# Reciprocal standard deviations of the token tiles on GpSimd in place of ScalarE, in an eight-core transformer-layer kernel

## What was changed

The two ScalarE instructions of each pair of tiles (logarithm, exponential) become two GpSimd instructions (add of 1e-5, power of -0.5). The conversions of the key block and of half of the value block go from ScalarE to GpSimd, that of the query block stands one tile earlier on VectorE, and two constants that ScalarE's queue loaded at the start are loaded later from GpSimd's. TensorE issues the first key block after the transposes of tile 4 and not before them, and the first query block one tile later; ScalarE takes the first key block one tile later.

```diff
-    EPSB = sb("epsb", 1, F32)
+    NEGH = sb("neg_half", 2, F32)
...
-                if t == 4:
-                    te.wait_ge(s_xt, t)
-                    for j in plan.head[0]:
-                        for i in range(plan.n_slots(jobs[j])):
-                            filler(j, i)
                 transposes(t)
...
-                if t >= 5:
+                if t >= 4:
                     if t % 4 == 0:
                         te.wait_ge(s_xt, t)
-                    for j in plan.head[t - 4]:
+                    here = plan.head[t - 4]
+                    if t == 4:
+                        here = here[:1]
+                    elif t == 5:
+                        here = plan.head[0][1:] + here
+                    for j in here:
...
-            sc.dma_start(out=EB, in_=eb_d).then_inc(s_con, 16)
-            sc.dma_start(out=ONE, in_=one_d).then_inc(s_con, 16)
-
-            def rstd(t):
-                c = t % 8
-                sc.wait_ge(s_st, 3 * (t + 2))
-                sc.activation(LNV[:, c:c + 2], MV[:, 2 * c + 1:2 * c + 4:2], AF.Ln,
-                              bias=EPSB).then_inc(s_rs, 1)
-                sc.wait_ge(s_rs, t + 1)
...
-                sc.activation(RSTD[:, c:c + 2], LNV[:, c:c + 2], AF.Exp,
-                              scale=-0.5).then_inc(s_rs, 1)
...
-            sc.wait_ge(s_ms, 2)
-            rstd(0)
             for t in range(NTT + 4):
-                if t >= 9 and t % 4 == 1:
+                if t >= 5 and t % 4 == 1:
                     first_keys(t // 4 - 1)
...
-                if t == 4:
-                    first_keys(0)
...
-                if t == 1:
-                    sc.wait_ge(s_wk_raw, 16)
-                    sc.activation(WKB[:, 0:1024], WK_RAW, AF.Copy).then_inc(s_wk_cast, 1)
-                if t == 4:
-                    sc.wait_ge(s_wv_raw, 16)
-                    sc.activation(WVB[:, 1024:2048], WV_RAW[:, 1024:2048],
-                                  AF.Copy).then_inc(s_wv_cast, 1)
...
-                if t == 3:
-                    rstd(4)
-                elif t % 2 == 0 and t != 2 and t + 2 < NTT:
-                    rstd(t + 2)
...
-                if t == 2:
+                if t == 1:
                     v.wait_ge(s_wq_raw, 16)
                     v.tensor_copy(WQB[:, 0:1024], WQ_RAW).then_inc(s_wq_cast, 1)
...
+            def rstd(t):
+                c = t % 8
+                gp.wait_ge(s_st, 3 * (t + 2))
+                gp.tensor_scalar(LNV[:, c:c + 2], MV[:, 2 * c + 1:2 * c + 4:2], 1e-5, None,
+                                 ALU.add).then_inc(s_rs, 1)
+                gp.wait_ge(s_rs, t + 1)
...
+                gp.tensor_tensor(RSTD[:, c:c + 2], LNV[:, c:c + 2], NEGH, ALU.pow).then_inc(s_rs, 1)
+
+            gp.wait_ge(s_ms, 2)
+            rstd(0)
+            rstd(2)
+            gp.wait_ge(s_wk_raw, 16)
+            gp.tensor_copy(WKB[:, 0:1024], WK_RAW).then_inc(s_wk_cast, 1)
+            rstd(4)
             load_wv(0)
-            gp.wait_ge(s_tp, 16)
+            gp.wait_ge(s_wv_raw, 16)
+            gp.tensor_copy(WVB[:, 1024:2048], WV_RAW[:, 1024:2048]).then_inc(s_wv_cast, 1)
+            for t in range(6, 18, 2):
+                rstd(t)
+            gp.dma_start(out=EB, in_=eb_d).then_inc(s_con, 16)
+            gp.dma_start(out=ONE, in_=one_d).then_inc(s_con, 16)
             gp.wait_ge(s_ms, 1)
...
             load_wk(1)
             load_wq(1)
+            for t in range(18, NTT, 2):
+                rstd(t)
             load_wk(2)
```

More of the change, by code:

```diff
@@ L733, in _ @@
             sc.dma_start(out=BQK, in_=bqk_d).then_inc(s_bqk, 16)
-            sc.dma_start(out=EB, in_=eb_d).then_inc(s_con, 16)
-            sc.dma_start(out=ONE, in_=one_d).then_inc(s_con, 16)
-            def rstd(t):
-                c = t % 8
-                sc.wait_ge(s_st, 3 * (t + 2))
-                sc.activation(LNV[:, c:c + 2], MV[:, 2 * c + 1:2 * c + 4:2], AF.Ln,
-                              bias=EPSB).then_inc(s_rs, 1)
-                sc.wait_ge(s_rs, t + 1)
-                if t >= 8:
-                    wait_normed(sc, t - 8)
-                    wait_normed(sc, t - 7)
-                sc.activation(RSTD[:, c:c + 2], LNV[:, c:c + 2], AF.Exp,
-                              scale=-0.5).then_inc(s_rs, 1)
             def normed(t):
@@ L810, in _ @@
             v.memset(BZ, 0.0).then_inc(s_ms, 1)
-            v.memset(EPSB, 1e-5).then_inc(s_ms, 1)
+            v.memset(NEGH, -0.5).then_inc(s_ms, 1)
             def stats(t):
@@ L1110, in load_wv @@
                                  ).then_inc(s_wv, 16)
-            load_wv(0)
-            gp.wait_ge(s_tp, 16)
+            def rstd(t):
[4 more added lines that the diff above has]
+                gp.wait_ge(s_rs, t + 1)
+                if t >= 8:
+                    wait_normed(gp, t - 8)
+                    wait_normed(gp, t - 7)
+                gp.tensor_tensor(RSTD[:, c:c + 2], LNV[:, c:c + 2], NEGH, ALU.pow).then_inc(s_rs, 1)
[5 more added lines that the diff above has]
+            rstd(4)
+            load_wv(0)
+            gp.wait_ge(s_wv_raw, 16)
[4 more added lines that the diff above has]
+            gp.dma_start(out=ONE, in_=one_d).then_inc(s_con, 16)
             gp.wait_ge(s_ms, 1)
```

## What the kernel has to compute

```python
def _layernorm(x, axis=-1, eps=1e-5):
    m = jnp.mean(x, axis=axis, keepdims=True)
    v = jnp.var(x, axis=axis, keepdims=True)
    return (x - m) / jnp.sqrt(v + eps)
...
    xn = _layernorm(x, axis=-1)
    x = x + _L0_attn_ref(xn, ...) + _L0_ffn_ref(xn, ...)
```

## Where the time went without the edit

| | |
|---|---|
| time, median of 3 runs | 2009.47 us (lowest 2009.42) |
| profiled execution: its time, its span | 2011.16 us, 2009.6 us |
| spans of the 8 cores | 2004.8 to 2009.6 us |
| granted TensorE clock, mean of each core | 0.998 to 1.000 |
| ScalarE busy | 1948.2 us (97% of the span) |
| TensorE busy | 1898.7 us (94%) |
| VectorE busy | 1615.9 us (80%) |
| GpSimd busy | 32.6 us (2%) |

### One profiled run, no edit

How to read it: one execution, slowest core, us unless ns; L and a number is a source line. 1 busy time by engine, 2 the same in 40 slices (tenths; PEclk the granted TensorE clock), 3 DMA queues, 4 the chain that set the end, 5 groups by cost and what they waited for, 6 DMA issues and landing times.

```text
span 2009.6 us, 48444 instructions; the slowest of 8 cores (2004.8 to 2009.6 us)
## 1 busy us (share of the span) xinstructions
PE 1898.7 (94%) x15432; PEld 761.1 (38%) x15432; DVE 1615.9 (80%) x1865; ACT 1948.2 (97%) x2139; POOL 32.6 (2%) x64
## 2 busy tenths in 40 slices
PE   4998999999999999999999999999989999999997
PEld 2543333344443333443333333345423333333322
DVE  5967877776778888888888878888877888888786
ACT  5999999999999999999999999999999999999996
POOL 0001001000000000000000000000000000000000
PEclk9999999999999999999999999999999999999999
DMA  7534012200012111002221111210002223323673
GB/s 224 169 69 64 2 33 44 51 2 2 2 25 64 58 49 44 12 2 56 64 67 51 54 64 51 56 44 2 7 1 43 91 80 106 116 85 109 208 226 136
DMA packets 65997, 132.19 MB, mean 66 GB/s; under 512 B 7776, under 2 KB 8800, under 8 KB 65504
## 3 DMA queue, kind: packets, MB, share of 16 engines
q1 hardware_dynamic: 55872, 112.75, 17.7%
q0 software_dynamic: 9312, 16.26, 5.3%
q10 hardware_dynamic: 576, 0.09, 0.0%
HBM read 99.19 MB, written 46.14 MB: 72 GB/s over the span
## 4 chain that ended last, share of the span: by engine, by line
PE 66%; ACT 14%; issue 13%; DVE 5%; DMA 1%; ACTq 0%; SPq 0%; DVEq 0%; POOL 0%
PE pF L521 22%; PE pS L621 21%; PE pO L636 17%; ACT pbuf L774 14%; PE pF L658 3%; DVE psum_p L944 2%; DMA slots<-x 1%; PE pF L522 1%; DVE st L817 1%; DVE st L818 1%; PE pS L623 1%; PE pS L520 1%; PE pF L520 0%; DVE xh L871 0%; DMA slots<-wi 0%
## 5 line engine op out<-in xcount | busy, mean ns | idle before, releaser
L774 ACT ACTIVATE pbuf<-pS 128x1024 f16<-128x1024 f32 x2048 | 1887.7, 1224 | 17.1 <-PE pS L623 16.5
L944 DVE TENSOR_TENSOR psum_p<-psum_p,pbuf 128x2048 f16<-128x2048 f16 x822 | 1003.7, 1221 | 61.3 <-ACT pbuf L774 19.5
L621 PE MATMUL pS<-qbuf,kbuf 64*128 64x512 f16 x1888 | 621.1, 380 | 46.4 <-ACT pbuf L774 33.5
L623 PE MATMUL pS<-qbuf,kbuf 64*128 64x512 f16 x1888 | 629.5, 384 | 0.0
L638 PE MATMUL pO<-pbuf,slots 128*64 128x512 f16 x2048 | 622.9, 385 | 0.0
L636 PE MATMUL pO<-pbuf,slots 128*64 128x512 f16 x2048 | 621.9, 385 | 0.6 <-ACT pbuf L774 0.5
L621 PEld LDWEIGHTS pS<-qbuf,kbuf 64*128 64x128 f16 x1888 | 150.6, 93 | 525.0 <-issue 519.3
L636 PEld LDWEIGHTS pO<-pbuf,slots 128*64 128x64 f16 x2048 | 185.6, 109 | 244.5 <-issue 157.7
L638 PEld LDWEIGHTS pO<-pbuf,slots 128*64 128x64 f16 x2048 | 186.1, 109 | 0.0
L854 DVE TENSOR_TENSOR xh<-pF,xh 128x512 f32<-128x512 f32 x124 | 85.7, 691 | 87.4 <-PE pF L522 87.0
L623 PEld LDWEIGHTS pS<-qbuf,kbuf 64*128 64x128 f16 x1888 | 155.6, 93 | 0.0
(11 more groups left out here) (104 smaller groups left out, 1813.5 us busy)
## 6 DMA issues: line engine op xcount, KB each, us to landing
part_scr<-xh SPq DMA_DIRECT2D x112, 256.0 KB, 2.1
slots<-x SPq DMA_DIRECT2D x32, 512.0 KB, 4.9
xh<-x SPq DMA_DIRECT2D x64, 256.0 KB, 3.0
xh<-part_scr SPq DMA_DIRECT2D x60, 256.0 KB, 2.9
xnt<-part_scr SPq DMA_DIRECT2D x52, 256.0 KB, 4.7
out<-xnt SPq DMA_DIRECT2D x52, 256.0 KB, 2.7
out<-xh SPq DMA_DIRECT2D x12, 256.0 KB, 2.6
wvb<-wr POOLq DMA_DIRECT2D x8, 256.0 KB, 4.9
```

The source lines that it names most:

```text
L621: te.matmul(b[:, 0:512], k[0:64, kc * 128:(kc + 1) * 128], q[0:64, :], start=True, stop=True)
L623: te.matmul(b[:, 512:1024], k[64:128, kc * 128:(kc + 1) * 128], q[64:128, :], start=True, stop=True, tile_position=(64, 0)).then_inc(s_sc, 1)
L774: sc.activation(pbuf(s)[:, (u % 2) * 1024:(u % 2 + 1) * 1024], ps[sbuf_of(u)], AF.Exp, bias=-LN64, scale=0.125).then_inc(s_ex, 1)
L944: v.tensor_tensor(psb(g), psb(g), pbuf(s), ALU.add).then_inc(s_add, 1)
```

## Expected

Only the head, about 125 us, changes: x tiles set the order in its first 40 us, VectorE limits from about 55 us. 2009.5 - 2 - 1 gives about 2006.5 us, range 2001 to 2013 us.

## Timing with the edit

New time over old: 1.0079, so slower.

The changed kernel takes 2026.43 us (median, 5 runs) against 2009.47 us: the ratio is 1.0079, with a 95% interval of 1.0065 to 1.0092. By the medians it is 17.0 us slower. Some executions of every kernel fall into a slower state, with a lower granted clock on some cores, and the ratios leave them out; the other three of the changed kernel's five runs took 2025.23, 2025.38 and 2026.43 us, so that the middle one is 16.0 us above the kernel before. The forecast was 2006.5 us, at most 2013.

What follows compares the result with a forecast made beforehand.

Steps and rivals of the forecast that it cites:

- VectorE limits the head from about 55 us on, and work taken from ScalarE buys nothing there.: Head, from about 55 us: VectorE runs nearly gapless, so taking 8.1 us plus about 2 us off ScalarE only shortens waits.
- Add and power end within the 1.10 us that a VectorE sum fills, so nothing is lost.: Between a pair's last variance and its normalization: GpSimd's new work, if done within 1.10 us, costs nothing.
- The strongest way to the other side: a slow power, 1 us of stall in each of some 13 pairs, 2022 us.: Rival in the head: add, power and hand-over take 2.1 us per pair, giving about 2022 us; no separate chance stated.
- The first pair no longer waits for the table load, and 2 us are gained early.: Head's start: the 1.28 us table load moves before ScalarE's first normalization; 2 of 4.7 us of early waits gained.
- 1 us is gained later, since ScalarE's queue no longer delays the deviations.: Later in the head: another 1 us gained from waits that ScalarE's queue order caused.
- The constants and the order of the first blocks count for nothing.: Head: the constants and the order of the first key and query blocks were counted as no gain.

## Review

### Why the prediction was wrong

The change made the kernel 17.0 us slower (2026.43 against 2009.47 us); the forecast was 3 us less than before. The main cause is the time from a pair's last variance to its normalization, which lies on VectorE's path and grew from 1.10 to 2.41 us when the reciprocal deviations moved from ScalarE to GpSimd. VectorE's wait for them rose from 7.1 to 20.9 us. With this move alone, the kernel took 2022.25 us, 12.9 us more than before; with all of the change but this move, 2012.18 us.

- *VectorE limits the head from about 55 us on, and work taken from ScalarE buys nothing there.* This held, up to the last normalization. ScalarE's busy time in the head fell by 6.6 us, and the head grew by 14.8 us in the mean of the cores. On the slowest cores the stretch from the seventh pair's normalization to the last one's took 52.7 us before and 64.2 us after, which is 11.5 us of the loss; behind the last one, the head took 20.0 and 19.9 us.
- *Add and power end within the 1.10 us that a VectorE sum fills, so nothing is lost.* This is the step that failed. The cost of the way over GpSimd beyond the sum was put at nothing though no row had a price for a power on GpSimd, or for GpSimd's arithmetic beside VectorE's sum. By themselves the add takes 0.22 us, the power 0.71 us, and with the hand-overs the way is about 1.4 us (the wait of the first pairs, when VectorE is idle): already too long for 1.10 us. And it does not run under the sum. GpSimd's add, begun 0.20 us after a sum of 1.23 us, lasted 1.10 us and ended with it; the power began only then, so VectorE stood idle for 1.23 us in the usual pair. With the sum moved behind the normalization, the add took 0.22 us in all pairs, the wait was 1.53 us in the usual pair, and the time stayed at 2026.42 us: the sum had covered only 0.30 us. The Trainium skill, page "GPSIMD Engine Reference", section "Specifications", says that GpSimd's interfaces to SBUF are shared with VectorE and contended by VectorE instructions with two SBUF inputs; the trace agrees, with 1.10 against 0.22 us.
- *The strongest way to the other side: a slow power, 1 us of stall in each of some 13 pairs, 2022 us.* The stall was named rightly, and its size a little small: 1.23 us is usual from the seventh pair on, and after the first 40 us the waits make 15.2 us in 12 pairs, where the kernel before had 2.5 us. But its cause was not a slow power alone: the add was held up until the sum was done, and the power came behind it. That 2022 us lies so near to the 2022.25 us of this move alone is thus in part luck. This rival deserved to be the forecast, or at least to lie inside the range.
- *The first pair no longer waits for the table load, and 2 us are gained early.* Not so. The wait before the first normalization fell from 2.08 to 1.37 us only, the next ones rose from 0.86 to about 1.4 us, and the table load of 1.28 us now stands in front of ScalarE's first normalization. Over the first 40 us the wait went from 4.7 to 5.6 us. In the mean of the eight cores VectorE did begin the third pair's normalization sooner, at 24.5 us and not at 27.0, but not by a shorter wait for the deviations; and by the fourth pair it was behind, at 36.0 us against 34.5.
- *1 us is gained later, since ScalarE's queue no longer delays the deviations.* Not so: after the first 40 us there were only 2.5 us of such waits to save, and the way over GpSimd made 15.2 us of them.
- *The constants and the order of the first blocks count for nothing.* This missed too, by less. The whole change costs 3 to 4 us more than the move of the deviations alone, and the traces place it between the third and the fourth pair. There VectorE waits 2.4 to 3.5 us for TensorE's first query block on every core; with the deviations alone moved it was 0 to 2.0 us, and in the kernel before 0 to 1.7 us. This points to the later first blocks. The order, the conversions and the constants were not tried one by one, so their shares stay open. GpSimd's conversions stretched two VectorE instructions by 1.67 and 0.56 us, but on that core VectorE waited for something else right behind them (2.40 us for the query block, 0.70 us for an x tile), so these need not have cost time.

That more cover helps was tried directly: with the statistics of one more tile (about 1.5 us) between the last variance and the normalization in ten pairs, the wait went from 20.9 to 8.4 us, and the time from 2026.43 to 2020.08 us. On the slowest core about half of the saved wait came back as waits for TensorE's value blocks. They follow stretches in which TensorE's granted clock was 0.50; on the core where it stayed at 1.00 from 54 to 92 us there were none in that stretch, and its head ended 5.8 us sooner. So more cover may be worth more than 6.4 us where the clock holds; the clock alone was not varied.

### What to carry to other kernels

A small step that moves to an idle engine is not priced by its busy time but by the way from the instruction ahead of it to the one behind it, hand-overs included; compare that way with the time the waiting engine has to fill. GpSimd's time beside VectorE must be counted with what VectorE runs in that moment: here a VectorE sum of two SBUF operands, 1.23 us long, covered only 0.30 us of GpSimd's work, and it took a tile's statistics behind the sum to cover the rest. Where a term has no row in the profile, put the slow case into the range.

### What the runs showed of the hardware

GpSimd's arithmetic and VectorE's can hold each other up, in both directions. A two-column add on GpSimd took 0.22 us alone and 1.10 us beside VectorE's sum. In the fifteenth pair the add was all but done when the sum began, and the power, 0.71 us elsewhere, took 1.46 us. In the other direction, in the changed kernel's timeline:

```profile
25.28 1.70 POOL L1079 DMA_DIRECT2D bvb<-bv_row  x2
25.51 0.81 DVE L922 TENSOR_SCALAR slots<-slots,mv,rstd 128x1024 f16<-128x1024 f32 x1 [1.43 <-POOL rstd L1092]
26.23 1.82 DVE L930 SCALAR_TENSOR_TENSOR nmr<-mv,rstd 128x1 f32<-128x1 f32 x1
...
26.98 1.05 POOL L1102 CAST wvb<-slots 128x1024 f16<-128x1024 f32 x1
```

VectorE's product of single columns, 0.15 us elsewhere, took 1.82 us and ended at 28.05, within 0.02 us of the end of GpSimd's conversion of 1024 columns (28.03). The DMA issues ahead of the conversion (the line at 25.28) do not do this by themselves: with the deviations alone moved, GpSimd issues the same DMAs and converts nothing, and the product beside them took 0.15 us. What held the product in the 0.75 us before the conversion's recorded start is not shown. A normalization (0.81 us elsewhere) took 1.37 us beside the other conversion. VectorE's statistics, which read one SBUF operand, kept their 0.68 us beside GpSimd's power. On GpSimd a power of two columns cost 0.71 us, over three times the add of the same size.
